# Small-head attention: value products in two runs per half batch, turned maxima before the second run, output projection once per four batches

## The edit

The value products of a half batch run as two runs of six chunks, in its steps 0 and 2, in place of four runs of three chunks, one in each step. In steps t = 2 and 6, which hold a unit M, M comes directly behind the first S unit and ahead of the value run and of scores12; before, it came behind scores12 and the second S unit. Y is computed for four batches at once, 224 columns in place of 56, in the first step of every fourth batch; its input is kept for four batches, in the space of the weights w.

```diff
@@ -277,21 +277,22 @@
     def of_step(self, n):
         b, t = divmod(n, 8)
         own = []
-        if t == 0 and 0 <= b - 2 < B:
-            own.append(("Y", b - 2, 0, "D"))
+        if t == 0 and b % 4 == 1 and 0 <= b - 5 < B:
+            own.append(("Y", (b - 5) // 4, 0, "D"))
         if t == 0 and 0 <= 2 * b - 2 < HB:
             own.append(("R", 2 * b - 2, 0, "D"))
         if t == 4 and 0 <= 2 * b - 1 < HB:
             own.append(("R", 2 * b - 1, 0, "D"))
-        if t in (2, 6) and 0 <= 2 * b + t // 4 + 1 < HB:
-            own.append(("M", 2 * b + t // 4 + 1, 0, "A"))
         if t in (2, 3, 4) and 0 <= b and b + 3 < B:
             own.append(("K", b + 3, t - 2, "A"))
         if t in (4, 5, 6) and 0 <= b and b + 1 < B:
             own.append(("V", b + 1, t - 4, "A"))
+        narrow = []
+        if t in (2, 6) and 0 <= 2 * b + t // 4 + 1 < HB:
+            narrow.append(("M", 2 * b + t // 4 + 1, 0, "A"))
         if not 0 <= n < 8 * B:
-            return own
-        return [("S", n, 0, "A"), ("S", n, 1, "A")] + own + [("S", n, 2, "A")]
+            return narrow + own
+        return [("S", n, 0, "A")] + narrow + [("S", n, 1, "A")] + own + [("S", n, 2, "A")]
 
     def filled(self, *what):
         return self.place[what] + 1
@@ -341,12 +342,12 @@
         CT = sb("ctxT", [P, 3, S2])
         PT = sb("probsT", [P, 2, KC, 4, TT])
         OS = sb("osum", [P, 2, TT])
-        Am = sb("heads_out", [P, 2, TT])
         PM = sb("partmax", [TT, 2, 4, 2])
         MX = sb("rowmax", [TT, 4, 3])
         HL = sb("maxparts", [TT, 2, 4, 2 + NM], BF16)
         IB = sb("ident_bf16", [TT, TT], BF16)
-        W = sb("w", [P, 6, P])
+        W = sb("w", [P, 7, P])
+        Am = W[:].rearrange("p a n -> p (a n)").rearrange("p (h x b q) -> p h x b q", h=2, x=2, b=4)
         WQK = sb("w_queries_keys", [P, 2, P])
         WV = sb("w_values", [P, P])
         WO = sb("w_out", [P, 2, 2, P])
@@ -434,7 +435,7 @@
                     sp.dma_start(KS[SROWS - 1:SROWS, slot], MB[:].unsqueeze(1).to_broadcast([1, 4, S2])
                                  ).then_inc(stacked[slot], 16)
 
-            sp.dma_start(W[:], src[name + "_attn_w"]).then_inc(s.w_loaded, 16)
+            sp.dma_start(W[:, 0:6, :], src[name + "_attn_w"]).then_inc(s.w_loaded, 16)
             load_context(0)
             if masked:
                 load_mask(0)
@@ -488,16 +489,17 @@
             def values(h, part):
 
                 b, u = divmod(h, 2)
-                wait_emptied(pe, plan.emptied("S", 4 * h + 3, (3 * part + 2) // 4))
+                wait_emptied(pe, plan.emptied("S", 4 * h + 3, part + 1))
                 if part == 0:
                     wait_emptied(pe, plan.emptied("V", b, 2))
                     if h:
                         pe.wait_ge(s.os_copied, h)
-                for c in range(3 * part, 3 * part + 3):
+                for c in range(6 * part, 6 * part + 6):
                     for g in range(4):
                         last = nc.tensor.matmul(PS[32 * g:32 * g + 32, 3, u * TT:(u + 1) * TT], V[:, b % 2, value_columns(c, 4 * u + g)],
                                                 PT[:, u, c, g, :], start=c == 0, stop=c == KC - 1, tile_position=(0, 32 * g))
-                last.then_inc(s.pv_done, 1)
+                if part == 1:
+                    last.then_inc(s.pv_done, 1)
 
             def unit(what, i, j, e):
                 bank = plan.bank(what, i, j)
@@ -527,10 +529,10 @@
                     pe.wait_ge(s.os_copied, i + 1)
                     last = nc.tensor.matmul(PS[:, bank, 0:TT], SEL[:], OS[:, i % 2, :], start=True, stop=True)
                 elif what == "Y":
-                    wait_emptied(pe, plan.emptied("R", 2 * i + 1, 0))
+                    wait_emptied(pe, plan.emptied("R", 8 * i + 7, 0))
                     for h in range(2):
                         for x in range(2):
-                            last = nc.tensor.matmul(PS[:, bank, 0:Q], WO[:, h, x, :], Am[:, h, x * Q:(x + 1) * Q],
+                            last = nc.tensor.matmul(PS[:, bank, 0:4 * Q], WO[:, h, x, :], Am[:, h, x].rearrange("p b q -> p (b q)"),
                                                     start=h + x == 0, stop=h + x == 2)
                 last.then_inc(s.filled, 1)
 
@@ -570,14 +572,14 @@
                 if 0 <= n + LEAD < 8 * B:
                     scores0(n + LEAD)
                 own = plan.steps[n]
-                for u in own[:1]:
+                ahead = 1 + [u[0] for u in own].index("M") if "M" in [u[0] for u in own] else 1
+                for u in own[:ahead]:
                     unit(*u)
-                h, part = n // 4 - 1, n % 4
-                if 0 <= h < HB:
-                    values(h, part)
+                if n % 2 == 0 and 0 <= n // 4 - 1 < HB:
+                    values(n // 4 - 1, n % 4 // 2)
                 if 0 <= n + LEAD < 8 * B:
                     scores12(n + LEAD)
-                for u in own[1:]:
+                for u in own[ahead:]:
                     unit(*u)
                 if n < 0:
                     for u in late[:1]:
@@ -650,7 +652,7 @@
                 if what == "S":
                     h, tau = divmod(i, 4)
                     if h >= 2 and tau == 0 and j == 0:
-                        act.wait_ge(s.pv_done, 4 * h - 4)
+                        act.wait_ge(s.pv_done, h - 1)
                     ins = nc.scalar.activation(PT[:, h % 2, 4 * j:4 * j + 4, tau, :],
                                                PS[:, bank, 0:HALF].rearrange("p (c n) -> p c n", c=4), ACT.Exp)
                 elif what == "K":
@@ -664,7 +666,7 @@
                         ins = nc.scalar.copy(to, PS[:, bank, 0:500])
                 elif what == "V":
                     if i >= 2:
-                        act.wait_ge(s.pv_done, 8 * i - 8)
+                        act.wait_ge(s.pv_done, 2 * i - 2)
                     act.wait_ge(s.ones_ready, 4)
                     at = PS[:, bank, :].rearrange("p (c t n) -> p c t n", c=4, t=8)
                     to = columns(i % 2, slice(4 * j, 4 * j + 4))[:, :, :, 0:16]
@@ -701,7 +703,7 @@
                     nc.scalar.copy(KP[:, b % 2, 0, at], KF[:, b % 2, at]).then_inc(s.hi_ready, 1)
 
             def copy_sums(h):
-                act.wait_ge(s.pv_done, 4 * h + 4)
+                act.wait_ge(s.pv_done, h + 1)
                 if h >= 2:
                     wait_emptied(act, plan.emptied("R", h - 2, 0))
                 nc.scalar.copy(OS[:, h % 2, :], PS[:, 3, h % 2 * TT:(h % 2 + 1) * TT]).then_inc(s.os_copied, 1)
@@ -780,11 +782,12 @@
                 dve.wait_ge(s.filled, plan.filled(what, i, j))
                 if what == "R":
                     link(nc.vector.reciprocal(PS[:, bank, 0:TT], PS[:, bank, 0:TT]))
-                    nc.vector.tensor_tensor(Am[:, i % 2, :], OS[:, i % 2, :], PS[:, bank, 0:TT], ALU.mult
-                                            ).then_inc(s.emptied_d, 1)
+                    b = i // 2
+                    nc.vector.tensor_tensor(Am[:, i % 2, :, b % 4, :], OS[:, i % 2, :].rearrange("p (x q) -> p x q", x=2),
+                                            PS[:, bank, 0:TT].rearrange("p (x q) -> p x q", x=2), ALU.mult).then_inc(s.emptied_d, 1)
                 elif what == "Y":
-                    x = k.xT[:, i * Q:(i + 1) * Q]
-                    nc.vector.scalar_tensor_tensor(x, PS[:, bank, 0:Q], bout[:], x, ALU.add, ALU.add
+                    x = k.xT[:, 4 * i * Q:4 * (i + 1) * Q]
+                    nc.vector.scalar_tensor_tensor(x, PS[:, bank, 0:4 * Q], bout[:], x, ALU.add, ALU.add
                                                    ).then_inc(s.emptied_d, 1)
 
             def max0(m):
```

## The computation

```
q = (x @ Wq.T).reshape(b, t, h, s)          # b 16, t 56, h 16, s 8
k_ = (context @ Wk.T).reshape(b, tc, h, s)  # tc 1500
v = (context @ Wv.T).reshape(b, tc, h, s)
q = q * inv4
k_ = k_ * inv4
dot = jnp.einsum('bthd,bchd->bhtc', q, k_)
attn = jax.nn.softmax(dot, axis=-1)
out = jnp.einsum('bhtc,bchd->bthd', attn, v).reshape(b, t, e)
return out @ Wo.T + bo
```

## The kernel as it stood

| | us |
|---|---|
| median of 3 runs (lowest to highest) | 2212.24 (2211.52 to 2214.69) |
| span of the one profiled execution, first to last instruction | 2210.2 |
| PE matmuls busy in it | 2062.2 (93%) |
| DVE busy | 1482.6 (67%) |
| ACT busy | 1200.2 (54%) |
| POOL busy | 752.7 (34%) |

### One profiled run, no edit

The page is one execution under the profiler, slowest core; times in us unless marked ns, Lnnn a source line. Parts: engine busy times, 40 slices in busy tenths (PEclk is TensorE's granted clock), DMA queues, the critical chain, the costliest instruction groups (busy, mean ns, idle before and its releaser), DMA issues. The chain is left out here.

```text
span 2210.2 us, 47308 instructions
## 1 busy us (share of the span) xinstructions
PE 2062.2 (93%) x18797; PEld 1505.9 (68%) x18797; DVE 1482.6 (67%) x3068; ACT 1200.2 (54%) x2313; POOL 752.7 (34%) x337
## 2 busy tenths in 40 slices
PE   5999999866999899999999999999997799999996
PEld 3677777655887455677777777777764457777774
DVE  5677777688986554566666666666626577777774
ACT  5877887634766222344444444444421467777763
POOL 6565566016875470112111211112000254433410
PEclk8999999967999898999999999999997889999997
DMA  6554544233540311231112211131000354544420
GB/s 161 148 148 132 159 134 132 63 85 97 143 136 20 79 38 39 70 104 66 60 60 82 97 60 60 60 100 62 1 1 25 87 159 126 149 126 139 122 79 9
DMA packets 94541, 199.78 MB, mean 90 GB/s; under 512 B 42113, under 2 KB 50353, under 8 KB 94066
## 3 DMA queue, kind: packets, MB, share of 16 engines
q1 hardware_dynamic: 94322, 196.75, 30.3%
HBM read 116.22 MB, written 0.65 MB: 53 GB/s over the span
## 5 line engine op out<-in xcount | busy, mean ns | idle before, releaser
L1630 PEld LDWEIGHTS L2ps<-L2probsT,L2values 125*128 125x128 f32 (+1 forms) x2688 | 317.4, 192 | 51.3 <-issue 48.9
L1611 PE MATMUL L2ps<-L2keys,L2qz 128*128 128x501 f32 x672 | 340.2, 590 | 0.9 <-DVE L2out_bias L1847 0.9
L1630 PE MATMUL L2ps<-L2probsT,L2values 125*128 125x128 f32 (+1 forms) x2688 | 318.5, 275 | 0.5 <-ACT L2probsT L1740 0.5
L1725 POOL TENSOR_TENSOR L2keys<-L2keys,L2mean_spread 127x1500 f32<-127x1500 f32 x15 | 50.9, 3395 | 583.0 <-DMA L2wqk<-L_moments 583.0
L1823 DVE CUSTOM_DVE_ANT_0 L2work<-L2ps,L2maskadd,L2big 128x1503 f32<-128x1503 f32 x112 | 199.5, 1781 | 72.9 <-PE L2ps L1611 72.7
L1625 PEld LDWEIGHTS L2ps<-const,L2work 128*126 128x126 f32 x1344 | 164.3, 140 | 118.7 <-issue 116.5
L654 ACT ACTIVATE L3probsT<-L3ps 128x448 f32<-128x448 f32 x384 | 196.0, 547 | 71.1 <-PE L3ps L511 66.5
L654 ACT ACTIVATE L0probsT<-L0ps 128x448 f32<-128x448 f32 x384 | 198.1, 551 | 47.7 <-PE L0ps L511 46.6
L1625 PE MATMUL L2ps<-const,L2work 128*126 128x128 f32 x1344 | 202.8, 273 | 3.5 <-DVE L2work L1832 3.1
L1742 ACT COPY L2qz<-L2ps 128x128 f32<-128x128 f32 x112 | 29.7, 265 | 304.7 <-PE L2ps L1630 304.7
L798 DVE TENSOR_REDUCE L0partmax<-L0ps 112x1 f32<-112x1000 f32 x128 | 153.4, 1199 | 58.1 <-PE L0ps L484 56.0
(11 more groups left out here) (479 smaller groups left out, 4164.7 us busy)
## 6 DMA issues: line engine op xcount, KB each, us to landing
L0key_stack<-L0key_parts SPq DMA_DIRECT2D x192, 187.5 KB
L3key_stack<-L3key_parts SPq DMA_DIRECT2D x192, 187.5 KB
L0ctxT<-in_ctxT SPq DMA_DIRECT2D x16, 750.0 KB, 4.4
L1rawT<-in_ctxT SPq DMA_DIRECT2D x16, 750.0 KB, 6.5
L2raw<-in_ctx SPq DMA_DIRECT2D x16, 750.0 KB
L3ctxT<-in_ctxT SPq DMA_DIRECT2D x16, 750.0 KB, 4.4
L2mean_spread<-L_moments SPq DMA_DIRECT2D x15, 750.0 KB, 6.7
L2wqk<-L_moments SPq DMA_DIRECT2D x15, 750.0 KB, 8.4
```

The lines of the kernel that those rows point to most:

```text
L1611: last = nc.tensor.matmul(PS[:, 3 * (m % 2) + c, 0:NPR], tile_rows(m), KT[:, m // RT % 2, 500 * c:500 * c + NPR], start=True, stop=True)
L1630: last = nc.tensor.matmul(PS[:, bank, 0:P], V[0:keys_in(c), i // RT % 2, c, :], PT[0:keys_in(c), i % 2, c, :], start=c == 0, stop=c == NCH ...
```

## Forecast, written ahead of the run

The prediction took the DVE chain of maxima that M waits for, not PE's sum, to bound the kernel; its terms came to about 1.5 us more per batch, 45 us in some 30 batches: 2255 us, 8 in 10 between 2218 and 2290.

## Measured

Run time went up by 4.4%.

The changed kernel takes 2308.17 us (median of 4 runs, 2304.76 to 2312.39) against 2213.16 us (2211.52 to 2214.69) for the kernel before, run beside it: a ratio of 1.0435, 95% interval 1.0419 to 1.0451. It is 95 us slower.

What follows compares the result with a forecast made beforehand.

Steps and rivals of the forecast that it cites:

- the wait at M: At M, PE comes early and waits for maxima from a DVE chain of about 5.9 us; values and scores12 stand behind.
- t=1 and t=2: Steps from scores12 of t=0 to that of t=2: from 5.3 to about 7.4 us.
- t=3: Step after the one into t=2: gets back only 1.1 us.
- t=4 and t=5: Steps into t=4 and t=5: their changes cancel but for 0.2 us.
- t=6 and t=7: Steps around the second M: a smaller wait at t=6, about 0.6 us.
- t=0: Step from 7 to 0: grows by 0.54 us, its 2.08 us being full on PE and DVE alike.
- PE's sum does not set the time: Whole attention: PE's saving of 2 us a batch, some 60 us in 32 batches, would not set the time.
- The wait at t=6: PE's wait at M of t=6, where it has V units to do: smaller, about 0.6 us.
- a double run of values behind M: The joined value run, standing with scores12 behind M: 0.71+0.54 = 1.25 us.

## Review

### Why the prediction was right on the wait at M and half too small in its size

The main cause of the slowdown is M's new place. M, the turning of the row maxima on PE, needs a result at the end of a chain on DVE; put in front of the value run and scores12, it makes PE wait and then do both late. With M alone put back into its old place, the changed kernel took 2230.09 us in place of 2308.17: 78 of the 95 us. With M alone moved in the kernel before, it took 2263.36 us, 51 us more than without.

The prediction added up, per batch, what each step (from the start of one scores12 to that of the next) gains or loses. The last column is the changed kernel with six needless matmuls in the wait at M of t=2, by which the clock held.

| change in us of the steps into | predicted | layer 0 | layer 3 | layer 3, wait filled |
|---|---|---|---|---|
| t=1 and t=2 | +2.1 | +2.90 | +2.84 | +2.07 |
| t=3 | -1.1 | -0.79 | -1.05 | -1.27 |
| t=4 and t=5 | -0.2 | -0.23 | -0.27 | -0.27 |
| t=6 and t=7 | +0.6 | +0.13 | +0.12 | +0.12 |
| t=0 | +0.54 | +1.53 | +1.10 | +1.10 |
| a batch | 1.5 (its terms add to 1.9) | +3.55 | +2.75 | +1.76 |

The sum itself was off: 2.1 less 1.1, 0.6 and 0.54, less 0.2, make 1.9 us and not 1.5, or 58 us in 30 batches and not 45 (the 0.2 us that steps 4 and 5 were to leave over is taken as a saving). That is the smaller part of the miss.

- **PE's sum does not set the time: right for the whole, though not for every step.** Saved starts of value runs, M merged with the value run, and the output projection run a quarter as often would have made some 60 us on a PE that was busy for 339.36 of 340 us. With M in its old place some of it showed: the steps t=4 to 7 took 12.84 us in place of 13.33 in layer 3. The other steps took it back. The projection gave nothing: for four batches at once or for each one the time was the same within the intervals (ratios 1.0069 and 1.0061 to the kernel before). It stands ahead of the DVE chain, and from scores12 of t=0 to that of t=2 a batch took 5.48 us without it, 5.74 us with one batch's and 6.51 us with four batches'; three of 5.48 and one of 6.51 are 5.74 on average. The Trainium skill, page Perfetto Trace Analysis, section Identifying the Most-Contended Engine, says that matmul busy time is no good measure of how near TensorE is to its limit and points, beside another measure, to the busy share of weight loads; the trace agrees: in the stretch with matmuls 99.8% busy, weight loads were busy 250.37 of 340 us (74%).
- **PE waits at M: right, and at t=2 well sized at full clock.** Predicted were about 7.4 us from scores12 of t=0 to that of t=2. With the wait filled, so that the clock held, the mean was 7.37 us; in the changed kernel it was 8.14 us in layer 3. The wait at t=6 was put at 0.6 us, and 0.67 us is what the timeline shows there; but it cost little against the kernel before, since the step into t=7 lost its value run and gave nearly all of it back.
- **The step that failed: a double run of values behind M was sized as 1.25 us.** That is its length at full clock. In 9 of 14 batches in layer 3 and 10 of 14 in layer 0 it came, right behind the wait at M, at a granted clock of 0.50, and in the batch read M with its value run took 2.73 us in place of 1.47. The prediction had no term for it. With six needless matmuls in the place of the wait the clock stayed at 1.00 and the kernel took 2277.42 us: 31 us are the half clock's.
- **A second term too small: the step into t=0 grows by 0.54 us.** It grew by 1.53 us in layer 0 and 1.10 in layer 3, some 22 us over 14 batches of each more than the term gave. The 0.54 us were the length of the longer run only; a run of six chunks also waits for exponentials that ACT has not yet written, 0.61 us in layer 3 and up to 1.1 in layer 0, where in the batch read ACT had a 0.62 us conversion of keys between the exponentials. That this wait makes the loss of the double runs (14 us slower with the double runs alone) is read from the trace and was not tried by a run of its own.

The parts add up: 2308.17 to 2277.42 with the wait filled (31 us, the clock), to 2230.09 with M back (47 us, the wait and what stands late behind it), to 2212.19 for the kernel before (18 us, the double runs, with the projection at about nothing). The 45 us predicted were meant for the second and third part together, which came to 65; the first was missing.

### What to carry to other kernels

An engine that works its queue in order should have independent work, not dependent work, in front of an instruction that waits: here merging two runs saved about 0.25 us (the half batch of steps 4 to 7: 0.49 us for two runs saved), and moving the one that waits to the front cost the wait and made all that stands behind it late. Before joining two runs of work, look which input of the joined run comes last, and before joining work for several batches, look whether a chain waits behind it; before trusting a fully busy PE, look whether its next wait is already due. And when a change makes PE wait, price the work behind the wait at both clocks.

### What the runs showed of the hardware

Behind the same 1.57 us of waiting at M one batch of the changed kernel ran at a granted clock of 0.50 (1.2 GHz) for 2.75 us and the next at 1.00 (2.4 GHz), with the same instructions. What PE did before was not the same: ahead of M it had also stood for 0.38, 0.41 and 0.44 us in the first batch, and for 0.34 and 0.44 us in the second, which ran the projection for four batches (1.74 us of matmuls) in its step t=0. Of the five batches of layer 3 in which the clock held, three ran that projection and two did not; with M alone moved, behind a wait of 1.62 us, the clock fell in 3 of 28 batches. What decides between two such batches no run here shows. With matmuls in the place of the longest gap the clock held in all 28 batches that were read: their steps into t=2 lie between 5.16 and 5.23 us. The Trainium skill, page TensorE: Matmul & The Clock Gate, section What's actually happening, gives two levels of the clock, 1.2 and 2.4 GHz, with the lower as the default; the trace agrees on the levels, 0.50 and 1.00. Needless matmuls on an engine that waits made a kernel 31 us faster here.
